# Attention score tiles of two heads by 512 queries, with sums and products taken half a chunk at a time

### Which function is being tuned?

```python
scores = jnp.einsum('bhnd,bhjcd->bhnjc', q, kc) / jnp.sqrt(Dh)      # j: chunks of 128 keys
scores = jnp.clip(scores, -10.0, 10.0)
scores = jnp.where(mask == 0, -10.0, scores)
attn = jax.nn.softmax(scores, axis=-1)                              # over the 128 keys of one chunk
ctx = jnp.einsum('bhnjc,bhjcd->bhnd', attn, vc)                     # summed over the chunks
```

### What does the change do?

All batches use tiles of two heads by 512 queries, so each half of the queries of a chunk is complete after two tiles. TensorE takes `sums` of half 0 after the second tile, and `sums` of half 1 and `times_v` of half 0 after the fourth; `times_v` of half 1 follows with the next chunk. The logarithm moves from tile 4j+7 to 4j+6, the inverse from 4j+9 (4j+8 for the last chunks) to 4j+7, the scaling from 4j+9 to 4j+8. Batch 0 keeps its tiles and takes the new order.

```diff
--- before.py
+++ after.py
@@ -56,7 +56,6 @@
     LO = float(np.exp(np.float32(-SCORE_CLIP)))
     HI = float(np.exp(np.float32(SCORE_CLIP)))
     E_SLOTS = 3
-    LAG = 2
     P_SLOTS = 2 * HEADS
     SLOTS = P_SLOTS + E_SLOTS
     EARLY = 2
@@ -241,9 +240,9 @@
         out_ready = sem("out_ready")
         out_stored = sem("out_stored")
 
-        LOG_AT = {4 * j + 7: j for j in range(NT - 1)}
-        R_AT = {4 * j + (9 if j < NT - 3 else 8): j for j in range(NT - 2)}
-        SCALE_AT = {4 * j + (9 if j < NT - 3 else 8): j for j in range(NT - 2)}
+        LOG_AT = {4 * j + 6: j for j in range(NT - 1)}
+        R_AT = {4 * j + 7: j for j in range(NT - 2)}
+        SCALE_AT = {4 * j + 8: j for j in range(NT - 2)}
         SUMMED = NT - 3
 
         TAIL_ACT = {0: ("elu", 6), 1: ("rstd", 0), 2: ("elu", 7), 11: ("rstd", 1)}
@@ -568,8 +567,8 @@
                                    start=True, stop=True)
                 mm.then_inc(v_ps, 1)
 
-            def scores(i, j, h):
-                g = j * HEADS + h
+            def scores(i, j, half, pair):
+                g = j * HEADS + 2 * half + pair
                 if g == 0:
                     pe.wait_ge(pT_act, i * NT - 1)
                     pe.wait_ge(pT_dve, i * NT - 1)
@@ -579,12 +578,11 @@
                     pe.wait_ge(pT_dve, i * NT)
                 else:
                     pe.wait_ge(exp_ready, i * NT * HEADS + g - 1)
-                if j == 0:
-                    pe.wait_ge(k_stacked[h], i * 4 * 16)
-                for half in range(NH):
-                    s = slice(half * HALF, (half + 1) * HALF)
-                    mm = pe.matmul(ps[g % 2][:, s], k_st[:, h, j * P:(j + 1) * P], q_st[:, h, s],
-                                   start=True, stop=True)
+                for h in (2 * pair, 2 * pair + 1):
+                    if g < 2:
+                        pe.wait_ge(k_stacked[h], i * 4 * 16)
+                    mm = pe.matmul(ps[pair][:, h % 2 * HALF:(h % 2 + 1) * HALF], k_st[:, h, j * P:(j + 1) * P],
+                                   q_st[:, h, half * HALF:(half + 1) * HALF], start=True, stop=True)
                 mm.then_inc(scores_ready, 1)
 
             def direct_scores(j, half):
@@ -605,9 +603,7 @@
             def first_layer(i, tail):
 
                 def probs(j, h, half):
-                    if i == 0:
-                        return slot(j * HEADS + 2 * half + h // 2)[:, h % 2 * HALF:(h % 2 + 1) * HALF]
-                    return slot(j * HEADS + h)[:, half * HALF:(half + 1) * HALF]
+                    return slot(j * HEADS + 2 * half + h // 2)[:, h % 2 * HALF:(h % 2 + 1) * HALF]
 
                 def times_v(j, half):
                     if j and half == 0:
@@ -627,10 +623,7 @@
                     mm.then_inc(u_ready, 1)
 
                 def sums(j, half):
-                    if i == 0:
-                        pe.wait_ge(probs_ready, j * HEADS + 2 * half + 2)
-                    elif half == 0:
-                        pe.wait_ge(probs_ready, i * NT * HEADS + (j + 1) * HEADS)
+                    pe.wait_ge(probs_ready, i * NT * HEADS + j * HEADS + 2 * half + 2)
                     if half == 0:
                         if j:
                             pe.wait_ge(log_ready, i * (NT + 1) + j)
@@ -643,18 +636,21 @@
                     mm.then_inc(sums_ready, 1)
 
 
-                for g in range(EARLY, NT * HEADS + HEADS + LAG, 2):
+                for g in range(EARLY, NT * HEADS + HEADS + 2, 2):
                     if g < NT * HEADS and i == 0:
                         direct_scores(g // HEADS, g % HEADS // 2)
                     elif g < NT * HEADS:
-                        for n in (g, g + 1):
-                            scores(i, n // HEADS, n % HEADS)
-                    for n in (g, g + 1):
-                        j, piece = divmod(n - HEADS - LAG, HEADS)
-                        if j >= 0 and piece < 2:
-                            sums(j, piece)
-                        elif j >= 0:
-                            times_v(j, piece - 2)
+                        for pair in range(2):
+                            scores(i, g // HEADS, g % HEADS // 2, pair)
+                    j = g // HEADS - 1
+                    if g % HEADS == 0:
+                        if j > 0:
+                            times_v(j - 1, 1)
+                        if 0 <= j < NT:
+                            sums(j, 0)
+                    elif j >= 0:
+                        sums(j, 1)
+                        times_v(j, 0)
 
             def layers(i, last):
 
@@ -731,10 +727,10 @@
                 for t in range(1, NT):
                     turn_p(t)
                     if t == NT - 1 and not last:
-                        scores(i + 1, 0, 0)
+                        scores(i + 1, 0, 0, 0)
                     times_wh(t - 1)
                 if not last:
-                    scores(i + 1, 0, 1)
+                    scores(i + 1, 0, 0, 1)
                 times_wh(NT - 1)
 
             def turn_adj(t):
@@ -811,15 +807,11 @@
                 for g in range(NT * HEADS):
                     j = g // HEADS
                     dve.wait_ge(exp_ready, i * NT * HEADS + g + 1)
-                    if i == 0:
-                        s = slice(g % HEADS // 2 * HALF, (g % HEADS // 2 + 1) * HALF)
-                        heads = slot(g).rearrange("p (h q) -> p h q", q=HALF)
-                        dve.scalar_tensor_tensor(out=heads, in0=heads, scalar=LO,
-                                                 in1=clip_t[:, j:j + 1, s].broadcast_to([P, 2, HALF]),
-                                                 op0=ALU.max, op1=ALU.min).then_inc(probs_ready, 1)
-                    else:
-                        dve.scalar_tensor_tensor(out=slot(g), in0=slot(g), scalar=LO, in1=clip_t[:, j, :],
-                                                 op0=ALU.max, op1=ALU.min).then_inc(probs_ready, 1)
+                    s = slice(g % HEADS // 2 * HALF, (g % HEADS // 2 + 1) * HALF)
+                    heads = slot(g).rearrange("p (h q) -> p h q", q=HALF)
+                    dve.scalar_tensor_tensor(out=heads, in0=heads, scalar=LO,
+                                             in1=clip_t[:, j:j + 1, s].broadcast_to([P, 2, HALF]),
+                                             op0=ALU.max, op1=ALU.min).then_inc(probs_ready, 1)
                     if g in SCALE_AT:
                         scale(i, SCALE_AT[g])
                     if end and g in TAIL_DVE:
```

### What does the profiler show before the change?

The page is one execution under the profiler, slowest core; times in us unless marked ns, Lnnn a source line. Parts: engine busy times, 40 slices in busy tenths (PEclk is TensorE's granted clock), DMA queues, the critical chain, the costliest instruction groups (busy, mean ns, idle before and its releaser), DMA issues.

```text
span 815.9 us, 13695 instructions
## 1 busy us (share of the span) xinstructions
PE 719.1 (88%) x5005; PEld 425.6 (52%) x5005; DVE 723.8 (89%) x1499; ACT 649.3 (80%) x892; POOL 64.1 (8%) x84
## 2 busy tenths in 40 slices
PE   6699989998989989899799998999898997989785
PEld 4222676336843478335773367533783347833475
DVE  2788888998899988998889989999979998899886
ACT  4688688886988778897788969888688977889474
POOL 0101000010101001010010100001010100101000
PEclk9799989999999979999899999999899998999898
DMA  7425375245634276142852437434662428505100
GB/s 257 104 53 98 72 171 114 56 87 117 151 84 91 53 174 137 52 92 59 186 136 48 91 84 165 115 65 78 134 153 64 91 53 184 127 27 104 27 1 27
DMA packets 40978, 81.11 MB, mean 99 GB/s; under 512 B 6096, under 2 KB 23504, under 8 KB 40912
## 3 DMA queue, kind: packets, MB, share of 16 engines
q0 software_dynamic: 10368, 37.75, 22.6%
q1 hardware_dynamic: 29680, 42.29, 21.6%
q10 hardware_dynamic: 864, 0.20, 0.2%
HBM read 8.92 MB, written 4.19 MB: 16 GB/s over the span
## 4 chain that ended last, share of the span: by engine, by line
PE 39%; DVE 29%; ACT 19%; issue 9%; DMA 3%; SPq 0%; DVEq 0%; ACTq 0%; POOLq 0%
PE ps_rest L641 6%; DVE p_sb L821 6%; DVE e_sb L821 6%; PE ps_u L626 6%; ACT p_sb L471 5%; PE ps_u L726 5%; PE ps L714 5%; PE ps L586 5%; ACT p_sb L465 4%; DVE u_sb L806 3%; ACT p_sb L404 2%; DVE p_sb L937 2%; DMA acc<-u_sb 2%; PE ps L599 2%; DVE u_sb L883 2%
## 5 line engine op out<-in xcount | busy, mean ns | idle before, releaser
L404 ACT ACTIVATE p_sb<-ps 128x1024 f32<-128x1024 f32 x184 | 178.7, 1027 | 16.3 <-PE ps L586 8.7
L821 DVE SCALAR_TENSOR_TENSOR p_sb<-p_sb,clip_t 128x1024 f32<-128x1024 f32 x161 | 188.2, 1214 | 0.0
L586 PE MATMUL ps<-q_st,k_st 128*128 128x512 f32 x448 | 141.0, 426 | 12.3 <-ACT p_sb L404 7.7
L626 PE MATMUL ps_u<-p_sb,v_sb 128*32 128x512 f32 x736 | 119.8, 598 | 13.0 <-DVE acc L806 8.3
L726 PE MATMUL ps_u<-u_sb,p_sb 128*128 128x128 f32 x1024 | 130.0, 282 | 0.0
L586 PEld LDWEIGHTS ps<-q_st,k_st 128*128 128x128 f32 x448 | 73.3, 188 | 105.3 <-ACT p_sb L404 67.7
L726 PEld LDWEIGHTS ps_u<-u_sb,p_sb 128*128 128x128 f32 x1024 | 125.8, 199 | 1.2
L641 PE MATMUL ps_rest<-p_sb,ones 128*32 128x512 f32 x736 | 120.9, 601 | 0.0
L714 PE MATMUL ps<-ident,p_sb 128*128 128x128 f32 x512 | 75.1, 293 | 33.2 <-ACT p_sb L471 32.6
L465 ACT ACTIVATE p_sb<-p_sb,sd_col 128x1024 f32<-128x1024 f32 x64 | 73.2, 1143 | 22.6 <-DVE row_max L937 22.6
L413 ACT ACTIVATE u_sb<-ps_rest 128x1024 f32<-128x1024 f32 (+1 forms) x72 | 66.6, 925 | 24.1 <-PE ps_rest L641 24.1
(11 more groups left out here) (117 smaller groups left out, 885.1 us busy)
## 6 DMA issues: line engine op xcount, KB each, us to landing
acc<-u_sb POOLq DMA_DIRECT2D x40, 512.0 KB, 4.5
q_st<-u_sb SPq DMA_DIRECT2D x112, 128.0 KB, 2.3
k_st<-u_sb SPq DMA_DIRECT2D x112, 128.0 KB, 2.4
xb_sb<-rows POOLq DMA_DIRECT2D x16, 512.0 KB, 5.0
xb_sb<-x_sb POOLq DMA_DIRECT2D x16, 512.0 KB, 5.8
x_sb<-in_x SPq DMA_DIRECT2D x8, 512.0 KB, 4.1
out_dram<-u_sb SPq DMA_DIRECT2D x16, 256.0 KB, 2.3
u_sb<-in_adj SPq DMA_DIRECT2D x4, 512.0 KB, 8.4
```

The source lines that it names most:

```text
L404: act.activation(slot(g), ps[g % 2][:], ACT.Exp, scale=SCALE).then_inc(exp_ready, 1)
L586: mm = pe.matmul(ps[g % 2][:, s], k_st[:, h, j * P:(j + 1) * P], q_st[:, h, s], start=True, stop=True)
L626: mm = pe.matmul(ps_u[d, s], v_sb[:, j, d], probs(j, h, half), start=True, stop=True)
L821: dve.scalar_tensor_tensor(out=slot(g), in0=slot(g), scalar=LO, in1=clip_t[:, j, :], op0=ALU.max, op1=ALU.min).then_inc(probs_ready, 1)
```

### How fast was the old version?

| what | value |
|---|---|
| time, median of 3 runs | 817.68 us (816.16 to 819.81) |
| profiled execution: its own time | 817.8 us |
| profiled execution: span | 815.9 us |
| TensorE (PE) busy | 719.1 us, 88% |
| VectorE (DVE) busy | 723.8 us, 89% |
| ScalarE (ACT) busy | 649.3 us, 80% |
| GpSimd (POOL) busy | 64.1 us, 8% |
| chain that ended last | PE 39%, DVE 29%, ACT 19%, issue 9%, DMA 3% |

### Faster or slower?

The kernel now needs 3.0% more time.

The kernel after took 842.92 us (837.97 to 844.24) against 817.18 us (816.16 to 819.81) for the kernel before in the same comparison: a ratio of 1.0296, with a 95% interval of 1.0254 to 1.0337. It is slower by about 3%. Its profiled execution, the fastest of those timed, took 837.97 us with a span of 836.0 us, 20.1 us more than the span of before.

What follows compares the result with a forecast made beforehand. The prediction took VectorE to bound batches 1 to 7 and ScalarE to pace batch 0. It summed 4.1 us lost in batch 0 and 4.9 us gained at batch ends to about -0.8 us, forecasting 817.0 us, range 811.5 to 823.5.

Steps and rivals of the forecast that it cites:

- the clips of batches 1 to 7 would keep their pace: Attention loop, batches 1 to 7: VectorE-bound, 45.56 of 45.74 us busy; clips unchanged in number and size, so no change.
- The forecast of -0.8 us: Whole kernel: 4.1 us lost in batch 0 less 4.9 us gained at the ends of seven batches.
- 4.1 us lost in batch 0: Batch 0, ScalarE-paced: one score gap loses its filler, 0.8 us a chunk, 6 chunks, 4.8 us, less 0.7 at its end.
- 4.9 us won at the ends of the others: Ends of batches 1 to 7: chunk 6's products ready earlier, accumulator chain moved earlier; 0.7 us a batch.
- the way to a slower end: Batches 1 to 7: TensorE starves VectorE by 0.15 us a chunk, 8 us, about 825 us; chance of slower 0.30.

### Why was the prediction wrong?

- It said that the clips of batches 1 to 7 would keep their pace, since VectorE was busy in nearly all of that stretch before and its work does not change. This step failed. First to last clip went from 48.46 to 52.14 us in each of these batches, 25.8 us in seven, while the clips themselves kept their length. The forecast of -0.8 us was 4.1 us lost in batch 0 less 4.9 us won at the ends of the others; these came out at 3.1 and 5.3 us, and the term for the clips, put at nothing, at 25.8 us.
- Its ground for this was weaker than it looked. VectorE's full stretch before showed that tiles lay ready for it, and not that its round was the longest: in a chunk of the third batch VectorE's round took 5.67 us and TensorE's 5.96 us, and what lay ready shrank until a clip began only 0.32 us behind the end of its exponential.
- The main cause is that the logarithm of a chunk now stands between the exponentials of the next chunk's third and fourth tile. That closes a loop over two engines: exponential of the fourth tile, scores into the buffer that it frees, products and sums that stand behind these scores on TensorE, two more score pairs, the sums for the logarithm, the logarithm, and the next fourth tile's exponential. The trace after gives its steps as 1.07 + 0.67 + 0.88 + 0.97 + 1.12 + 1.14 + 0.92 = 6.77 us a chunk, above VectorE's 5.67 us. With the logarithm alone moved back behind the fourth tile, and all else as in the kernel after, the ratio to the kernel before was 1.0066 instead of 1.0296. With only the new kernel's three tables (the places of logarithm, inverse and scaling) put into the old one, the logarithm's loop took 7.62 us a chunk and the kernel 895.32 us, in a single execution. With the second half's products put between the two score pairs, to fill TensorE's wait, the kernel took 837.27 us and a chunk 6.56 us, where about 6.2 us had been worked out from the loop: TensorE's work grew as its groups were split, so the loop's steps do not simply add and subtract.
- It did see what the logarithm's place does, but in batch 0 alone, where all four score matmuls wait for both buffers. For the other batches it gave the logarithm's place no price. There each score buffer is waited for by itself, but that is not slack enough, because TensorE works in program order: products whose inputs have long been ready start only behind the scores that wait (idle 0.54 us, until the exponential ended). The Trainium skill states this order in "PSUM — Partial Sum Buffer", section "Engine vs sequencer instructions": matmuls start and complete in program order. This trace agrees: the products start at 269.48, right behind the scores that had waited until 268.81.
- It named as the way to a slower end that each score pair would be tied more closely to the scaling of the chunk before, by 0.15 us a chunk. The outcome lies on that side, but mainly by another mechanism and with a larger price. The kernel with only the logarithm moved back keeps that closer tie, and its clips take 49.65 us a batch, 2.5 us less than in the kernel after. The 1.2 us that remain above the 48.46 us of before are 0.15 us a chunk, the size that was named; whether the tie makes them, or the earlier inverse and scaling, stays open.
- The gain at the end of a batch was right: 0.7 us were counted, and 0.8 us came (5.97 to 5.18 us), with the wait of 0.69 us for the products gone. A part of it is luck, as the slower clips leave the accumulating DMA more time: with the logarithm moved back, five of these seven ends gained 0.56 us, and the sum of the accumulator waited 0.31 us for the DMA.
- The loss in batch 0 had the right mechanism. For a chunk it was put somewhat low, 0.8 us against 1.02 us measured (6.34 to 7.36 us), as one gap for scores stays bare at 1.23 us. For the whole batch it was put too high, 4.1 us against 3.1 us: five chunks in the middle grew by this, not six, and the first two chunks and the end became shorter.
- VectorE's new gaps of up to 0.63 us come back in every chunk. The Trainium skill says in "Perfetto Trace Analysis", section "Optimization Strategy", that a gap which repeats on the engine that should be saturated can mean too little SBUF or PSUM for the next tile. Here a score buffer is indeed what is waited for, but the number of buffers did not change: with the logarithm back in its place and the same two buffers, VectorE's waits in a batch's clips fell from 2.9 to 0.8 us.

What stays open: the executions of the kernel after spread from 837.97 to 844.24 us and only the fastest has a trace, so 20.1 us of the 25.7 us between the medians are accounted for. The change's tiles, the earlier inverse and the earlier scaling were not timed by themselves.

### What carries over to other kernels?

An engine that is busy throughout may only be working off what lies ready, and it sets the pace only as long as no other engine's round and no loop of waits over the other engines is longer than its own round. Before an instruction moves ahead of another on an in-order engine, follow what stands behind the second one, across engines and with everything queued behind each wait, until the chain returns to where it began, and add the steps from the trace. Here 0.9 us of logarithm, moved by one tile, closed a loop of 6.77 us against rounds of 5.67 us on VectorE and 5.96 us on TensorE.

### What did the runs show of the hardware?

Score matmuls cost more in small groups: two score pairs in one group took 1.12 us on TensorE (271.33 to 272.45 in the kernel after), and the same two pairs with products between them took 0.66 us each (268.56 to 269.22 and 270.22 to 270.88 in the kernel with the second half's products put there), at a granted clock of 1.00 both times. So putting another group between them cost TensorE about 0.2 us.
